# Five graph hops: one 192-column matmul a step, or two of 96 columns into the same PSUM columns

### Which function is being tuned?

```python
h = relu(layernorm(x)); x = x + cheb_layer(h)        # two hops:  agg = segment_sum((h*s)[src], dst)
h = relu(layernorm(x)); x = x + edge_max_layers(h)   # per edge: x[src] @ W_msg + attr @ W_edge, segment_max
h = relu(layernorm(x)); x = x + two_hops(h)          # h = segment_sum(norm * h[src], dst), twice
h = relu(layernorm(x)); x = x + sage_layer(h)        # two hops:  mean of neighbours, then two dense products
```

### What was edited?

In `hop`, each step (b, j) of hops 1 to 5 issues two matmuls with the same weights, first with the high half and then with the low half of the operand, 96 columns each. Both accumulate into PSUM columns 0 to 95 of the bank, where before one matmul wrote columns 0 to 191. PSUM then holds the sum of both halves, so `add_sums` has one VectorE step a block instead of two, and the semaphore between the two goes.

```diff
-                    mm = pe.matmul(PS[b % 5][:, 0:2 * D], by_slot[:, :, b, j],
-                                   operand[:, j, :, :].rearrange("p k d -> p (k d)"),
-                                   start=(j == 0), stop=(j == J - 1))
+                    for half in range(2):
+                        mm = pe.matmul(PS[b % 5][:, 0:D], by_slot[:, :, b, j], operand[:, j, half, :],
+                                       start=(j == 0 and half == 0), stop=(j == J - 1 and half == 1))
                     if j == J - 1:
                         mm.then_inc(s_hmm, 1)
...
                     dve.wait_ge(s_hmm, J * k + b + 1)
                     dve.scalar_tensor_tensor(total[:, b, :], PS[b % 5][:, 0:D], factor[:, by, b:b + 1], total[:, b, :],
-                                             ALU.mult, ALU.add).then_inc(s_half_sum, 1)
-                    halves[0] += 1
-                    dve.wait_ge(s_half_sum, halves[0])
-                    dve.scalar_tensor_tensor(total[:, b, :], PS[b % 5][:, D:2 * D], factor[:, by, b:b + 1],
-                                             total[:, b, :], ALU.mult, ALU.add).then_inc(s_hsum, 1)
+                                             ALU.mult, ALU.add).then_inc(s_hsum, 1)
```

More of the change, by code:

```diff
@@ L211, in gnn_kernel @@
         s_hi0 = sem("chebyshev_high_halves_ready")
-        s_half_sum = sem("hop_high_halves_added")
         s_w1 = sem("edge_weights_loaded")
@@ L994, in _ @@
             asks = [0]
-            halves = [0]
             def v(instruction):
```

### What did one profiled run look like?

One profiled execution on the slowest core, in us unless ns is written; L12 is line 12 of the kernel. 1 busy time (PEld: TensorE's weight loads), 2 busy tenths in 40 slices (PEclk: granted clock), 3 DMA queues, 4 the chain that ended last, 5 costly groups with the idle time before them and its releaser, 6 DMA issues.

```text
span 1390.6 us, 54530 instructions
## 1 busy us (share of the span) xinstructions
PE 1180.5 (85%) x21429; PEld 1128.2 (81%) x21429; DVE 1024.5 (74%) x3277; ACT 262.3 (19%) x633; POOL 624.5 (45%) x647
## 2 busy tenths in 40 slices
PE   0739998979999999999179999999998049899999
PEld 0428998878999999999179999999998049888888
DVE  6469993668989998899427999999997495564432
ACT  0567663121000000000050000000000011122110
POOL 4500000006777777777547777777777530000000
PEclk9757999998999999999658999999999569999999
DMA  5430003413454554544313455555455540000000
GB/s 135 127 106 2 2 2 105 194 51 102 145 149 131 148 156 137 148 134 146 96 54 101 141 151 148 145 144 147 135 149 154 168 152 2 2 1 1 2 9 29
DMA packets 68568, 140.81 MB, mean 101 GB/s; under 512 B 25915, under 2 KB 28460, under 8 KB 66956
## 3 DMA queue, kind: packets, MB, share of 16 engines
q1 hardware_dynamic: 47452, 104.12, 21.4%
q0 software_dynamic: 21040, 35.63, 12.5%
HBM read 81.96 MB, written 55.27 MB: 99 GB/s over the span
## 4 chain that ended last, share of the span: by engine, by line
PE 67%; DVE 12%; issue 6%; POOL 6%; DMA 5%; ACT 3%; DVEq 1%; POOLq 0%; ACTq 0%; SPq 0%
PE psall L741 33%; PE psall L676 17%; PE psall L602 5%; POOL A L475 5%; PE psall L733 4%; DMA A<-y_d,idx_ring 2%; PE psall L713 2%; DVE A L1085 2%; PE psall L613 2%; PE psall L589 2%; DVE A L1068 2%; POOL HL L475 2%; DVE X L1309 1%; DVE X L1310 1%; ACT A L902 1%
## 5 line engine op out<-in xcount | busy, mean ns | idle before, releaser
L475 POOL DMA_INDIRECT A<-y_d,idx_ring x546 | 537.8, 985 | 196.7 <-issue 175.1
L741 PE MATMUL psall<-HL,A 128*128 128x96 f16 x14300 | 622.1, 207 | 0.0
L741 PEld LDWEIGHTS psall<-HL,A 128*128 128x128 f16 x14300 | 614.6, 98 | 5.2 <-DVE A L1068 0.5
L1068 DVE TENSOR_SCALAR A<-A 128x768 f16<-128x768 f16 (+1 forms) x1300 | 435.5, 359 | 22.1 <-PE psall L741 19.3
L676 PE MATMUL psall<-HL,A 128*128 128x192 f16 x1875 | 161.4, 249 | 49.5 <-DMA A<-lent_d 42.0
L676 PEld LDWEIGHTS psall<-HL,A 128*128 128x128 f16 x1875 | 160.0, 139 | 50.7 <-DMA A<-lent_d 42.2
L1085 DVE SCALAR_TENSOR_TENSOR A<-A,reset 128x96 f32<-128x96 f32 x546 | 168.8, 309 | 1.0
L868 ACT ACTIVATE idx_ring<-src_i 128x16 int32 (+1 forms) x54 | 11.5, 216 | 641.6 <-DMA A<-y_d,idx_ring 641.6
L1076 DVE TENSOR_TENSOR A<-psall,A 128x288 f32<-128x288 f32 x208 | 81.4, 411 | 49.3 <-DMA A<-y_d,idx_ring 42.0
L676 PE MATMUL psall<-G,A 128*128 128x192 f16 x1250 | 104.4, 246 | 4.0 <-DVE top L1474 2.9
L676 PEld LDWEIGHTS psall<-G,A 128*128 128x128 f16 x1250 | 103.7, 139 | 4.4 <-DVE top L1474 3.0
(11 more groups left out here) (211 smaller groups left out, 820.9 us busy)
## 6 DMA issues: line engine op xcount, KB each, us to landing
run_d<-A SPq DMA_DIRECT2D x104, 384.0 KB
A<-in_edge_attr SPq DMA_DIRECT2D x54, 256.0 KB
A<-in_src_t SPq DMA_DIRECT2D x28, 384.0 KB
A<-in_src_t SPq DMA_DIRECT2D x28, 320.0 KB
A<-y_d,idx_ring POOLq DMA_INDIRECT x546
lent_d<-A SPq DMA_DIRECT2D x1, 8352.5 KB, 28.1
A<-lent_d SPq DMA_DIRECT2D x5, 1670.5 KB, 6.6
X<-in_x SPq DMA_DIRECT2D x2, 1200.0 KB, 6.5
```

The source lines that it names most:

```text
L475: return pool.indirect_dma_start(out=dest, out_offset=None, in_=table, in_offset=bass.IndirectOffsetOnAxis(ap=index, axis=0))
L741: mm = pe.matmul(bank[q][:, i * D:(i + 1) * D], pick[:, j, a, :], parts[:, j, k, :], start=False, stop=(j == J - 1 and k == 1 and i == Q - 1))
L1068: return dve.tensor_scalar(pick[:, j, 0:picks, :].rearrange("p a e -> p (a e)"), own_slot[:, z, 0:picks, :].rearrange("p a e -> p (a e)"), ...
```

### What were the times without the change?

| what | value |
|---|---|
| timed runs | 1395.19, 1784.12 and 1784.56 us (median 1784.12) |
| profiled execution | 1392.45 us, span 1390.6 us, mean granted TensorE clock 0.921 |
| TensorE matmul busy | 1180.5 us, 85% of the span |
| VectorE busy | 1024.5 us, 74% |
| share of the chain that ended last | PE 67%, DVE 12%, issue 6%, POOL 6%, DMA 5%, ACT 3% |
| L676, matmuls of hops 1 to 5 | 1875 + 1250 records, 161.4 + 104.4 us busy |
| L1044 and L1048 in H, add the halves (hops 1, 3 and 4 among them) | L1044: 100 records, 31.4 us busy, 77.0 us idle before them |

### What happened to the run time?

Slower: a run takes 9.1% more time than it did.

The kernel with the change takes 1520.62 us (median of 4 executions, 1516.9 to 1521.71). The ratio to the kernel before is 1.0907, with a 95% interval of 1.0868 to 1.0946: slower by 9%. Two of the first executions of the kernel before took 1784 us; they are left out of this ratio, no later one came near them (14 more took 1391.56 to 1402.94 us), and nothing here explains them.

What follows compares the result with a forecast made beforehand. The prediction took TensorE to set the end in the five hops after the first, with VectorE only following. It summed 1392.45 + 125 - 4 - 3 to about 1511 us, range 1480 to 1550 us.

Steps and rivals of the forecast that it cites:

- The reading from hop 0: Hops 1 to 5: split steps at the first hop's 61.4 ns a matmul, each block 1.00 us longer, 125 us added.
- The rival: Hops 1 to 5: 96-column matmuls pass at the edge loop's 43.5 ns, adding only 13 us; within 2% had chance 0.06.
- the sum behind 1402: Whole kernel: 125 blocks add only 13 us at 43.5 ns a matmul, removed VectorE steps give back 4, about 1402 us.
- the base: Whole kernel before the change: the profiled execution, 1392.45 us, taken instead of the two timed runs near 1784 us.
- the removed VectorE steps: One step of about 0.32 us a block, mostly hidden behind TensorE; exposed at hop ends and group closes, some 4 us off.
- What is hidden under waits: Around the dense layers: a few microseconds of added TensorE time may hide under waits, 3 us off in the sum.

### Why slower was right, and which terms of the sum failed

**The main cause.** Each hop step was split into two matmuls of 96 columns, and each of them loads its 128 x 128 weights anew (6250 loads for 6250 matmuls in the trace), from columns 1250 bytes apart. That load sets a pace of 61 to 62 ns, more than a matmul of 96 columns takes without it. A step costs about 123 ns instead of 82.9 ns, and nearly all of the 3125 steps lie on the chain that sets the end. Shown directly: with the same two matmuls into the same PSUM columns, but the weights side by side, the kernel took 1402.31 us instead of 1520.62, and the pace was 42.7 ns. With one matmul of 192 columns, weights side by side or 625 apart gave the same time (43.50 and 43.54 us for the last 21 blocks): there the load is hidden. With two matmuls of 48 columns the pace stayed at 61.5 ns, so the columns do not make it.

**The reading from hop 0 was right.** The prediction took the price of a split step from the first hop, which already ran in that form from the same strided weights: 3.07 us a block, 61.4 ns a matmul. Measured after: 65.57 us for 1050 matmuls, 62.4 ns. It reckoned with 125 us more of TensorE time, less 4 and 3 us given back, so 118 us in all. The five hops got some 122.5 us longer between the two traces, with everything given back already in it.

**The rival was rightly set aside, and for the right reason.** In the two edge layers 96-column matmuls pass every 43.5 ns, and at that pace the change would have cost little, about 1402 us in all. The prediction held that the weights of those layers are not strided. Given unstrided weights, the hops did run at 42.7 ns, and the kernel took 1402.31 us. That the total agrees to 1 us is partly luck, for the sum behind 1402 has the same base and the same 4 us in it that are judged next.

**What failed first: the base.** The sum began at one profiled execution, 1392.45 us, and not at the median of the timed runs then known, 1784.12 us, against which 1511 us would be a fall of 15% and no rise. The prediction had no row that shows why. Later executions of the same kernel bear the choice out without explaining it (14 took 1391.56 to 1402.94 us). The base chosen was also low: 13 of them have a median of 1396.12 us, 3.7 us more, and the two edge layers alone, whose code is the same, differ by 6.4 us between the two traces.

**What failed second: the removed VectorE steps were sized too high.** The prediction took off 4 us for them. With the second VectorE step of each block left out and the matmuls as before, the kernel took 1395.04 us beside 1396.12: 1 us, with an interval that reaches from 3.9 us less to 1.1 us more. In the kernel before, TensorE stood still for that second step only twice in all the hops, for 2.6 us together; with one step a block, the two waits for the sum were still 1.8 us.

**What is hidden under waits was near.** The prediction took off another 3 us. In hop 2 of the kernel before, TensorE had stood still twice, once until VectorE had its next operand and once until VectorE had added a block:

```profile
1139.51 4.34 PE L676 MATMUL psall<-HL,A 128*128 128x192 f16 x50 [1.01 <-DVE HL L1037]
1145.03 2.20 PE L676 MATMUL psall<-HL,A 128*128 128x192 f16 x24 [1.18 <-DVE H L1048]
```

After the change it runs 1250 matmuls in one piece of 78.31 us, as the slower hop no longer catches up with VectorE:

```profile
1159.89 78.31 PE psall L676 x1250
```

Those are 2.2 us. Some 0.9 us of them belong to the VectorE steps: with those alone left out, the two waits were 0.44 and 0.82 us.

**The distance.** Of the 10 us between 1511 and 1520.62 us, 3.7 us are the base, 3 us the VectorE steps and about 1 us the waits. The rest, 2 to 3 us, was not traced to one place; the last 21 blocks got 1.05 us longer each where 1.00 us was reckoned.

**The load and its stride.** The page "TensorE: Matmul & The Clock Gate" of the Trainium skill, section "Back-to-back issue gap", says that the spacing of a stream of weight loads and matmuls is set by both. The traces agree: 42.7 ns and 61 ns for the same 96 columns, by the load alone, and 82.9 ns for 192 columns, whatever the load. The page "SBUF — State Buffer" of the Trainium skill, section "Door 1: The DMA port swizzle", states that each read that crosses into a new 16-byte line pays a penalty, while two or more reads in one line run at full bandwidth. The runs fit it: a stride of 2 values (four reads a line) ran at 42.7 ns, a stride of 625 at 61 to 62. Whether the step lies at the line's width, no run here shows.

### What carries over to other kernels?

A matmul that streams few columns can be held to the pace of its weight load (61 ns here, with strided weights, at 96 columns and at 48), so before splitting one into two with the same weights, look for a loop in the same trace that already has the short form *and the same stride of weights*; a loop of the same shape with packed weights (here 43.5 ns against 61.4) would have priced this change at a tenth of its cost. VectorE work that follows a TensorE-bound loop is worth next to nothing while TensorE does not wait for it: 125 steps of 0.32 us, 40 us of busy time, came to 1 us. Where short matmuls are needed, weights that lie side by side, or two values apart, take nearly all of the loss away (1402.31 and 1400.63 us, beside 1396.12 us with whole matmuls); where the weights must lie far apart, keep the columns of both halves in one matmul.

### What did the runs show of the hardware that was not expected?

A busy TensorE was granted half its clock. With two 48-column matmuls a step, TensorE had no gap in the last 64.54 us, and the granted clock there was 0.50 (1.2 GHz); it had been 1.00 in hop 0, with 96 columns. Between hop 0 and hop 1 TensorE stands still for 4.4 us in that kernel and 4.3 us in the changed one. Afterwards the changed kernel, with 96 columns, had 0.52 from 234 to 240 us and 1.00 from 240 to 260 us; with 48 columns it stayed at 0.50 from 234 to 345 us. The pace of the hop did not suffer (61.5 ns), but the dense layers among the hops did (557 instead of 357 ns a matmul).

The changed kernel shows what half the clock does to 96 columns. In its last hop, in windows (us, busy of PE, PEld, DVE, ACT, POOL, granted clock, DMA share, GB/s):

```profile
1450.91:1456.37 5.46, 5.46 (x77) 5.46 (x78) 1.59 (x5) 0.00 (x0) 0.00 (x0) 0.69 0.04 10
1456.37:1461.84 5.47, 5.47 (x93) 5.47 (x92) 0.64 (x2) 0.00 (x0) 0.00 (x0) 1.00 0.12 37
...
1505.55:1511.02 5.47, 5.47 (x93) 5.47 (x92) 0.64 (x2) 0.00 (x0) 0.00 (x0) 1.00 0.00 0
```

In the first slice the clock was 0.69 and 77 matmuls passed, in the ten slices behind it 92 or 93. With high and low half in PSUM columns of their own, the same stretch had a clock of 1.00 throughout, 89 matmuls passed in its first 5.45 us, and it took 63.93 us instead of 65.57. Those 12 more matmuls of 61 ns are 0.7 us of the 1.6; the rest is spread over the slices in which both had a clock of 1.00, and no run says why. The start of hop 1 shows the same in the changed kernel: its first 70 matmuls took 5.79 us at a clock of 0.52, about 80 ns from the start of one to the next (a record there is 281 ns long), and at 1.00 they pass every 61 ns. So with this strided load half the clock cost nothing at 48 columns, and about 19 ns a matmul at 96.
